# Two query heads apart as 64 weight columns and two key pairs apart as 128 moving columns, in a windowed grouped-head attention

### What does this kernel compute?

```python
def A(x):                                  # H=16, KVH=4, HD=8, WINDOW=32
    h = layernorm(x, g1, b1)
    q, k, v = heads(h @ Wq + bq), heads(h @ Wk + bk), heads(h @ Wv + bv)
    k, v = repeat(k, 4), repeat(v, 4)      # each key head serves 4 query heads
    q, k = rope(q), rope(k)
    scores = q @ k.T / sqrt(HD)
    scores = where((col <= row) & (row - col < WINDOW), scores, -1e9)
    x = x + (softmax(scores) @ v) @ Wo + bo
    return x + gelu(layernorm(x, g2, b2) @ Wf1 + bf1) @ Wf2 + bf2
def B(x):                                  # two layers, 8 heads of 64, WINDOW 64
    for l in range(2):
        x = x + local_attention(rotary_xpos(l2norm(q, k)), v) @ wo[l]
        x = x + gated_mlp(layernorm(shift_token(x)))
    return x
```

### What does the change do?

`qZ` now holds the queries in 2 blocks instead of 4: each block has the queries of the window with every other head zeroed out (heads 0 and 2, or 1 and 3), and a new `kZ` holds the keys in 2 blocks with heads 0 and 1, or 2 and 3, kept. A score product then has 64 weight columns and up to 128 moving columns, writes 64 of the 128 PSUM partitions, and even and odd windows go to different halves. The number of score products is unchanged. The weighing of a piece becomes 8 products with 64 moving columns instead of 4 with 128; the value products of a batch are 64 instead of 32, and `vbd` (zeroed by GpSimd at the start of each batch) is twice as large and is filled by 4 copies instead of 2. The output projection is 4 products of 64 rows and 512 columns instead of 16 of 32 rows and 256 columns. VectorE separates the keys, ScalarE the queries; before both separated queries. Blank lines are left out of the diff.

```diff
--- before.py
+++ after.py
@@ -62,7 +62,7 @@
-STAGES = [("in", 4), ("a_proj", 8), ("a_wo", 4), ("a_ln", 2)]
+STAGES = [("in", 4), ("a_proj", 8), ("a_wo", 2), ("a_ln", 2)]
 for _l in range(LAYERS):
     STAGES += [(f"qk{_l}0", 8 if _l == 0 else 5)] + [("a_ln_mean", 2)] * (_l == 0) + [(f"mix{_l}", 16)]
     STAGES += [(f"wo{_l}", 1), (f"a_hid{_l}0", 2), (f"ln{_l}", 1), (f"a_hid{_l}1", 2),
@@ -116,7 +116,7 @@
         wa_s = sb("wa_s", [P, WA_N])
-        wo_s = sb("wo_s", [P, A_GRP, D])
+        wo_s = sb("wo_s", [P, 2, D])
         wf1_s = sb("wf1_s", [P, A_FF * P])
         wf2_s = sb("wf2_s", [P, A_FF, P])
         vec_s = sb("vec_s", [P, V_N])
@@ -154,7 +154,7 @@
-        with (nc.sbuf_tensor("qZ", [P, T // A_WIN, A_GRP, A_WIN], F32) as qZ, nc.sbuf_tensor("kD", [P, T], F32) as kD,
+        with (nc.sbuf_tensor("qZ", [P, T // A_WIN, 2, A_WIN], F32) as qZ, nc.sbuf_tensor("kZ", [P, 2, T], F32) as kZ,
               nc.sbuf_tensor("O_sb", [P, 2, A_W, A_KV, A_HD], F32) as O_sb,
               nc.sbuf_tensor("OT", [P, TILES, P], F32) as OT, nc.sbuf_tensor("H_sb", [P, 2, CH], F32) as H_sb):
             pass
@@ -162,7 +162,7 @@
         vB = sb("vB", [P, TILES, B_H * B_HD])
         vS = sb("vS", [P, TILES, B_H * B_HD])
-        vbd = vS[:, 4:8, :].rearrange("p a (w g e) -> p (a w) g e", g=A_KV, e=2 * A_E)
+        vbd = vS[:, :, :].rearrange("p a (w g e) -> p (a w) g e", g=A_KV, e=2 * A_E)
         x_tok = vS[:, 2:4, :].rearrange("p a (t d) -> p (a t) d", d=D)
         hA = sb("hA", [P, T])
@@ -373,9 +373,9 @@
                           start=True, stop=True).then_inc(setup_mm, 1)
                 pe.wait_ge(setup_v, 1)
-                for j in range(A_GRP):
+                for j in range(2):
                     mm = pe.matmul(bank[:, 1, 0:1], wo_s[:, j, :], bias[:, V_BVR:V_BVR + 1],
-                                   start=(j == 0), stop=(j == A_GRP - 1))
+                                   start=(j == 0), stop=(j == 1))
                 mm.then_inc(setup_mm, 1)
             @block.vector
@@ -500,7 +500,7 @@
                                 if br < 0:
                                     taken(pool, USE0["a_proj"] + c * 4 + 2 * k)
                                     taken(pool, USE0["a_proj"] + c * 4 + 2 * k + 1)
-                                    dst = sq[:, c, :] if k else kD[:, cc(c)]
+                                    dst = sq[:, c if k else 2 + c, :]
                                 else:
                                     continue
                                 pool.tensor_tensor(dst, pc[:, j % 2, :], ps_[:, j % 2, :],
@@ -526,7 +526,6 @@
                     def group_scores(n, pieces):
                         if n == 0:
-                            pe.wait_ge(sum_rdy, pair(-1, CHUNKS - 1, 0) + 1)
                             for i in range(USE0["a_wo"] - RING, USE0["a_wo"]):
                                 taken(pe, i)
                         else:
@@ -540,13 +539,14 @@
                                       skip_group_check=True)
                         for w in range(A_W):
                             for m in range(n, n + pieces):
-                                g = m % A_KV
+                                g, half = m % A_KV, w % 2
                                 r = slice(32 * g, 32 * g + 32)
                                 q0 = (m // A_KV * A_W + w) * A_WIN
                                 k0 = max(q0 - A_WIN, 0)
-                                n0 = (w + 1) * 2 * A_WIN - (q0 + A_WIN - k0)
-                                mm = pe.matmul(bank[:, m % 4, n0:(w + 1) * 2 * A_WIN], qZ[r, q0 // A_WIN, :, :].rearrange("p j q -> p (j q)"),
-                                               kD[r, k0:q0 + A_WIN], start=False, stop=(w == A_W - 1),
+                                dst = bank[64 * half:64 * half + 64, m % 4, w // 2 * P:(w // 2 + 1) * P]
+                                dst = dst.rearrange("p (j k) -> p j k", j=2)[:, :, A_WIN - (q0 - k0):]
+                                mm = pe.matmul(dst, qZ[r, q0 // A_WIN, :, :].rearrange("p j q -> p (j q)"),
+                                               kZ[r, :, k0:q0 + A_WIN], start=False, stop=(w >= A_W - 2),
                                                skip_group_check=True)
                         mm.then_inc(a_scored, 1)
@@ -565,14 +565,17 @@
                         pe.wait_ge(a_laid, n + 1)
                         quarter, g = n // A_KV, n % A_KV
                         if n == 0:
-                            pe.wait_ge(a_vlaid, 2)
+                            pe.wait_ge(a_vlaid, 4)
                             pe.wait_ge(a_ones, 2)
                         if g == 0 and quarter >= 2:
                             pe.wait_ge(a_kept, quarter - 1)
-                        for m in range(4):
-                            mm = pe.matmul(head_bank[quarter % 2][32 * m:32 * m + 32, g * P:(g + 1) * P],
-                                           vbd[:, quarter * 4 + m, g, :], a_probT[:, n % 4, m * P:(m + 1) * P],
-                                           start=True, stop=True, skip_group_check=True)
+                        for half in range(2):
+                            for m in range(4):
+                                at = 64 * half
+                                mm = pe.matmul(head_bank[quarter % 2][32 * m:32 * m + 32, g * P + at:g * P + at + 64],
+                                               vbd[:, quarter * A_W + 2 * m + half, g, :],
+                                               a_probT[:, n % 4, m * P + at:m * P + at + 64],
+                                               start=True, stop=True, skip_group_check=True)
                         mm.then_inc(a_heads, 1)
                     def group_tokens(quarter):
@@ -611,13 +614,13 @@
                         u = USE0["a_wo"]
                         pe.wait_ge(a_kept, A_QUARTERS)
                         pe.wait_ge(a_less, A_PIECES)
-                        for j in range(A_GRP):
-                            for w in range(4):
-                                r = slice(32 * w, 32 * w + 32)
-                                mm = pe.matmul(bank[:, (u + w) % RING, 0:TILES * A_WIN], wo_s[r, j, :],
-                                               OT[r, :, j * A_WIN:(j + 1) * A_WIN], start=(j == 0),
-                                               stop=(j == A_GRP - 1), skip_group_check=True)
-                                if j == A_GRP - 1:
+                        heads = OT[:, :, :].rearrange("p t (a j q) -> p (t a) j q", j=2, q=A_WIN)
+                        for j in range(2):
+                            for w in range(2):
+                                r = slice(64 * w, 64 * w + 64)
+                                mm = pe.matmul(bank[:, (u + w) % RING, :], wo_s[r, j, :], heads[r, :, j, :],
+                                               start=(j == 0), stop=(j == 1), skip_group_check=True)
+                                if j == 1:
                                     mm.then_inc(mm_full, 1)
                     def window_scores(l, t):
@@ -746,17 +749,17 @@
                         for k, (w0, w1_) in enumerate(((WA_K, WA_KR), (WA_Q, WA_QR))):
                             product(u + c * 4 + 2 * k, [(wa_s[:, w0:w0 + P], hT[:, cc(c)])])
                             product(u + c * 4 + 2 * k + 1, [(wa_s[:, w1_:w1_ + P], hT[:, cc(c)])])
-                    for wp in range(T // (2 * A_WIN)):
+                    for w in range(T // A_WIN):
                         for half in range(2):
-                            at = (2 * wp + half) * A_WIN
-                            mm = pe.matmul(head_bank[0][64 * half:64 * half + 64, wp * 32:(wp + 1) * 32],
-                                           hTz[:, at:at + 2 * A_WIN], wa_s[:, WA_V:WA_V + 32], start=True, stop=True,
-                                           skip_group_check=True)
+                            at = w % 16 * 32
+                            mm = pe.matmul(head_bank[w // 16][64 * half:64 * half + 64, at:at + 32],
+                                           hTz[:, w * A_WIN:(w + 2) * A_WIN], wa_s[:, WA_V:WA_V + 32], start=True,
+                                           stop=True, skip_group_check=True)
                     mm.then_inc(a_val, 1)
                     attention()
                     group_out()
                     layernorm("a_ln", lambda c: aT[:, cc(c)],
-                              lambda c: [taken(pe, USE0["a_wo"] + w) for w in range(4)])
+                              lambda c: [taken(pe, USE0["a_wo"] + w) for w in range(2)])
                     pe.wait_ge(late_in, 16 * 4)
                     for l in range(LAYERS):
@@ -1017,9 +1020,10 @@
                     act.wait_ge(a_zero, 1)
                     for half in range(2):
                         r = slice(64 * half, 64 * half + 64)
-                        act.activation(vbd[r, :, :, A_E * half:A_E * half + A_HD],
-                                       head_bank[0][r, :].rearrange("p (w g d) -> p w g d", g=A_KV, d=A_HD),
```

(41 more changed lines are left out.)

### What did one profiled run look like?

How to read it: one execution, slowest core, us unless ns; L and a number is a source line. 1 busy time by engine, 2 the same in 40 slices (tenths; PEclk the granted TensorE clock), 3 DMA queues, 4 the chain that set the end, 5 groups by cost and what they waited for, 6 DMA issues and landing times. The chain is left out here.

```text
span 1287.4 us, 23373 instructions
## 1 busy us (share of the span) xinstructions
PE 1083.3 (84%) x8754; PEld 592.5 (46%) x8754; DVE 873.1 (68%) x1930; ACT 749.3 (58%) x1672; POOL 97.2 (8%) x100
## 2 busy tenths in 40 slices
PE   4988899888698889978869878996986987998797
PEld 4663463255365345335437426432634733633452
DVE  5547865985355896598446498578845659848864
ACT  0347585677234867559614577655852555956673
POOL 0100010011010011002010001000202000200010
PEclk9788799979879989998988898998997888999899
DMA  7002300320000330140010031023001014002300
GB/s 278 18 1 92 101 3 22 110 63 17 19 18 1 115 79 1 57 125 13 17 35 2 33 125 37 1 89 104 3 16 36 1 66 127 2 1 107 87 18 17
DMA packets 39196, 66.18 MB, mean 51 GB/s; under 512 B 5408, under 2 KB 19232, under 8 KB 37152
## 3 DMA queue, kind: packets, MB, share of 16 engines
q1 hardware_dynamic: 37920, 62.43, 15.7%
q10 hardware_dynamic: 1152, 2.10, 0.4%
HBM read 13.12 MB, written 2.10 MB: 12 GB/s over the span
## 5 line engine op out<-in xcount | busy, mean ns | idle before, releaser
L512 POOL TENSOR_TENSOR prob<-prob,recb 128x512 f32<-128x512 f32 x64 | 66.7, 1041 | 952.0 <-DVE recb L1196 952.0
L522 PE MATMUL bank<-hTz,wb_s 128*128 128x512 f32 x256 | 129.1, 617 | 0.1
L927 ACT ACTIVATE prob<-bank,negb,inv_norm 128x128 f32<-128x128 f32 x256 | 120.9, 576 | 0.1
L1040 ACT ACTIVATE raw<-bank,vec_s 128x512 f32<-128x512 f32 x128 | 88.9, 694 | 42.1 <-PE bank L522 22.1
L933 ACT ACTIVATE prob<-bank,negb,inv_norm 128x128 f32<-128x128 f32 x256 | 104.5, 595 | 0.0
L1126 DVE TENSOR_TENSOR pc<-raw,tab_s 128x512 f32<-128x512 f32 x128 | 87.6, 684 | 20.8 <-ACT raw L1040 20.7
L522 PE MATMUL bank<-hTz,w_s 128*128 128x512 f32 (+1 forms) x192 | 87.8, 602 | 12.2 <-DVE hTz L1221 12.2
L1130 DVE TENSOR_TENSOR ps_<-rot,tab_s 128x512 f32<-128x512 f32 x128 | 87.7, 685 | 9.5 <-DMA rot<-raw 8.9
L1173 DVE TENSOR_REDUCE negb<-bank 128x8 f32<-128x1024 f32 x64 | 78.1, 1221 | 16.4 <-PE bank L644 15.7
L1105 DVE TENSOR_TENSOR qk<-pc,ps_ 128x512 f32<-128x512 f32 x128 | 87.6, 684 | 0.0
L658 PE MATMUL bank<-ident_s,prob 128*128 128x128 f32 x512 | 79.0, 296 | 6.8 <-POOL prob L512 6.6
(11 more groups left out here) (166 smaller groups left out, 2112.0 us busy)
## 6 DMA issues: line engine op xcount, KB each, us to landing
rot<-raw SPq DMA_DIRECT2D x256, 128.0 KB, 2.1
vS<-vB SPq DMA_DIRECT2D x24, 512.0 KB, 5.0
vS<-vB SPq DMA_DIRECT2D x8, 384.0 KB, 6.8
xn_tok<-x SPq DMA_DIRECT2D x5, 512.0 KB, 3.5
tab_s<-tabs SPq DMA_DIRECT2D x1, 2048.0 KB, 21.0
vS<-x SPq DMA_DIRECT2D x4, 512.0 KB, 3.6
out<-vS SPq DMA_DIRECT2D x8, 256.0 KB, 2.4
wb_s<-wb SPq DMA_DIRECT2D x1, 1536.0 KB, 16.6
```

The lines of the kernel that those rows point to most:

```text
L522: mm = pe.matmul(bank[0:m, i % RING, 0:n], lhs, rhs, start=(q == 0), stop=(q == len(parts) - 1))
L927: ins = act.activation(prob[:, t % 2, 0, h, :], s_bank[t % 2][:, 0, h * P:(h + 1) * P], ACT.Exp, bias=negb[:, t % 2, 0, h:h + 1], scale=qu ...
L1040: act.activation(raw[:, jb % 4, :], bank[:, i % RING, :], ACT.Identity, scale=vec_s[:, g:g + 1]).then_inc(raw_rdy, 1)
```

### How long did it take before?

| | value |
|---|---|
| time, median of 3 | 1291.66 us |
| profiled execution: time, span | 1289.1 us, 1287.4 us |
| TensorE matmul busy | 1083.3 us (84%), 8754 records |
| TensorE weight load busy | 592.5 us (46%) |
| VectorE busy | 873.1 us (68%) |
| ScalarE busy | 749.3 us (58%) |
| GpSimd busy | 97.2 us (8%) |
| mean granted TensorE clock | 0.92 |
| score products of A (L548), matmul busy | 79.8 us, 1024 records |

### What was expected?

The prediction took TensorE to set the pace in branch A's attention. It summed 36 - 10 - 6 - 2 - 3 = 15 us saved, so 1276 us, with 1262 to 1293 as the range.

### Faster or slower?

The kernel now needs 3.6% less time.

The kernel after takes 1243.88 us (median of 4 runs, 1242.59 to 1246.79), the kernel before 1294.51 us beside it; the ratio worked out from the single runs is 0.9643, 95% interval 0.9600 to 0.9686. The profiled executions, one of each kernel, have spans of 1287.4 and 1243.5 us, 43.9 us apart.

The account below looks back on a forecast made before the run.

Parts of the forecast that it names:

- net gain of 15 us: Whole kernel: 36 us saved on branch A's scores, less 10, 6, 2 and 3 us of costs, giving about 1276 us.
- held the granted clock fixed: Branch A scoring: 9 pairs at half clock saving 1.7 us each and 23 at full clock saving 0.89, 36 us.
- charged 10 us for a doubled weighing: Branch A weighing: 16 loads of 20 ns a piece instead of 8, some 0.15 us for each of 64 pieces.
- about 9 pairs of pieces at half clock: Branch A score loads: 74.8 us busy against 59.5 for 32 pairs at 1.86, so about 9 pairs' worth at half clock.
- it might stay at half for longer: Strongest way to no gain: thinner TensorE work, three more half-clock pairs a batch, some 2 us each, costing 24 us, giving 1300.
- The price from branch B's scores: 32 records with 64 weight and 128 moving columns take 1.04 us in branch B, so a pair saves 0.89 at full clock.
- the 3 us that the prediction let VectorE and ScalarE keep back: Branch A scoring: VectorE's idle 1.23 us per pair nearly used up, so its chain and ScalarE's keep back some 3 us.
- the doubled value products: Value products double from 2.06 us, partly hidden behind VectorE's last rotation: 1.5 us per batch, 6 in all.
- the clearing and copies: The longer clearing and the four copies cost perhaps 1 to 2 us.
- The output projection, called even: Output projection stays even, since its row groups run side by side.

### Why was the prediction wrong?

The prediction had the direction and the mechanism of the pace, but a net gain of 15 us where some 50 were measured. Two of its steps failed: it held the granted clock fixed, and it charged 10 us for a doubled weighing that cost nothing.

**Main cause of the outcome.** The kernel went from 1294.5 to 1243.9 us because TensorE, which set the pace in the scoring of branch A, finishes its score products sooner: its clock hardly ever falls to half there any more, and at full clock the products of a pair of pieces take 1.03 us instead of 1.93. In the profiled executions, one of each kernel, the scoring of the four batches fell from 138.6 to 93.1 us, 45.5 us. The new kernel with 128 instead of 64 weight columns in each score product (and 128 moving columns) took 115.3 us for it, all at full clock. So 138.6 - 115.3 = 23.3 us go with the granted clock, and 115.3 - 93.1 = 22.2 us with the pace at full clock. Of the 23.3 us, 17.3 came with the moving columns alone: with 128 weight columns and 64 moving, the new kernel took 132.6 us for the scoring, with 40.9 us of half clock. The other 6.0 us lie between that and the old kernel, which has the same score size and 57.9 us of half clock; whether other parts of the change or the execution made this difference is open. The split follows the order of steps. Taken the other way round, the clock weighs less: with 64 weight and 64 moving columns, and so half of the keys left out, 27.2 us of the scoring ran at half clock, and the kernel took 1246.1 us.

**The failed step: the clock was held fixed.** The prediction counted about 9 pairs of pieces at half clock, left them there, and let each save 1.7 us on its score products, which is 9 x (1.7 - 0.89) = 7.3 us above the full-clock saving. The half-clock time within the scoring went from 57.9 to 3.4 us instead, worth 23.3 us. A pair that no longer runs at half clock saves more than its score products do: in the first batch of the old kernel, with the granted clock at 0.50, score loads start 7.72 us apart, against 4.25 at full clock.

```profile
54.52 3.49 PEld L548 LDWEIGHTS bank<-kD,qZ 32*128 32x128 f32 x32 [0.84 <-issue]
...
62.24 3.49 PEld L548 LDWEIGHTS bank<-kD,qZ 32*128 32x128 f32 x32 [0.84 <-issue]
```

The one thing that the prediction said of a change of the clock, that it might stay at half for longer as TensorE's work thins, pointed the wrong way. How busy TensorE's records are does not tell where it falls: it fell and stayed down with records busy 4.00 of 4.00 us before, and stayed up with 2.66 of 4.00 after. What made the difference in the runs is the moving columns of the score products. With 128 weight columns and 64 moving, in the kernel that was otherwise the new one, the half-clock stretches came back (40.9 us of them) and the time was 1279.2 us; with 128 moving and the same 58 ns a record, there were none and it was 1266.3 us. The Trainium skill, in "TensorE: Matmul & The Clock Gate", Part 1, says that the gate is set by how busy the engine has recently been. The rows here agree only if that is not the busy time that the profile counts.

**The second failed step: the weighing was charged 10 us and cost nothing.** The prediction added eight more weight loads of 20 ns to each of 64 pieces. In the new kernel with the old score size (128 weight and 64 moving columns), pairs of pieces came 4.26 us apart with the doubled weighing, against 4.25 in the old kernel with the single one. The stretch from weighing to the next transpose is 0.36 us in both kernels: before, 0.16 us of loads and 0.20 us in which the next load waited for nothing that the profile shows; after, 0.27 us of loads and a rest too short to be listed. The added loads went into time that was already spent.

**The pace at full clock was nearly right, and by the right mechanism, but counted for too many pairs.** The price from branch B's scores, 1.04 us for 32 records with 64 weight and 128 moving columns, became 1.03 us. Over 32 pairs at 0.89 us that is 28.5 us, less the 3 us that the prediction let VectorE and ScalarE keep back; 22.2 us were measured. What is missing is at the start of each batch. The third pair of the second batch starts 2.91 us after the second one in the kernel after, and 2.92 us after it with 128 weight columns at full clock, so the shorter products save nothing there:

```profile
353.42 1.10 PE L548 MATMUL bank<-kZ,qZ 32*64 32x64 f32 x32
...
356.33 1.10 PE L548 MATMUL bank<-kZ,qZ 32*64 32x128 f32 x32
```

```profile
361.59 2.05 PE L548 MATMUL bank<-kZ,qZ 32*128 32x64 f32 x32
364.20 0.38 PE L538 MATMUL bank<-cbf_s 128*128 128x512 bf16 x1 [0.55 <-DVE a_prob L1146]
364.51 2.05 PE L548 MATMUL bank<-kZ,qZ 32*128 32x128 f32 x32
```

The next pair follows after 3.44 us against 3.43. In the kernel after, TensorE's mask loads wait for VectorE's subtraction of the maxima before both of these pairs, as the view of waits of its second batch's scoring says (total us, times, longest):

```profile
PEld bank L538 <- DVE a_prob L1146: 2.5, 2, 1.5
```

So 24 of the 32 pairs gain, about 0.95 us each (3.36 instead of 4.31 us between steady pairs, both with 128 moving columns), which is 22.8 us. Further on VectorE's waits for scores are 0.36 us or less a pair, and 0.58 us before the last one, against 1.23 in the steady pairs before.

**The costs ahead of the scores were right in their sum.** Predicted 6 us for the doubled value products and 1 to 2 for the clearing and copies; measured 8.7 us from the start of the batches to the scores, and 5.8 to 10.7 us in the three other variants of the new kernel, with the same work. The value products take 3.93 us instead of 2.06, 7.5 us over four batches when nothing hides it. In the first batch VectorE's eight normalising operations, which run beside the clearing, took 5.14 instead of 3.44 us, with the clearing at 3.51 instead of 1.80; in the other batches they took 2.14 us before and 2.14 to 2.38 after.

**Small terms.** The output projection, called even, gave 3.9 us in the profiled executions. Where both kernels ran it at full clock, in the second batch, it took 3.48 instead of 3.75 us, with VectorE's sums at 1.41 instead of 1.66, so the four wide products bring about 1 us in four batches; the other 3 go with the clock, which was at half for 14.4 us of this stage before and 6.6 after. The rest of the batch gave 4.7 us. It is 983.3 us in both kernels with the old value products and projection, and 978.4 to 980.0 in the four with the new ones, so it doesn't come from the size of the scores; what in it got shorter was not looked for.

Added up against the profiled executions, the 15 us of the prediction become about 44: 16 more from the clock, 10 from the weighing, 8.6 from the projection and the rest, less 3.3 at the pace, 0.7 ahead of the scores and 1.7 between the scores and the projection.

### What carries over to other kernels?

Before pricing a change to TensorE's work, look at the granted clock of the very stretch, by windows: if it is at half while TensorE is busy, ask what streams there, and price a whole round at either clock, not only the products that change. Products with few moving columns beside many weight columns can lose twice, by the weight load that paces them and by the clock; holding two blocks apart on the moving side won both back here. A measured pair in another stage with the wanted shape is a good price for the pace, but not for the clock.

### What did the runs show that was not expected?

- Adding work made the kernel faster: 128 instead of 64 moving columns in each score product, at the same 128 weight columns and the same 58 ns a record, took the time from 1279.2 to 1266.3 us.
- Half the weight columns load in less than half the time when the loads go round four tiles (areas of the array, here 32 rows by 64 columns): 32 records with 64 weight and 64 moving columns took 0.62 us, 19 ns from one to the next, against 58 ns with 128 weight columns. With 128 moving columns it was 1.03 us, 32 ns each, so there the streaming sets the pace, not the load. These are paces, not the time of one load, which was 133 ns (median record of the run with 64 and 64 columns), so several were under way at once. The Trainium skill, in "TensorE: Matmul & The Clock Gate", section "LDWEIGHTS (loading the stationary operand)", has the load time go as the columns over 1.2, an estimate of 53 ns for 64 columns; neither number of the run agrees with it, and the measured ones decide.
- The spread of the runs goes with the granted clock. The seven runs of the kernel before lie between 1282.9 us at a mean clock of 0.925 and 1300.8 us at 0.910, 17.9 us apart; the four of the kernel after, with little half-clock time left in its scoring, lie within 4.2 us.
